# Two rows of an expert convolution at a time, from four combinations of its input rows

## The chip, the core and the metric

One core of a Trainium2 chip runs the whole program; the other cores are not used. The metric is the time of one execution on the device in microseconds (us); of several runs the median is given. PE is TensorE, ACT is ScalarE, DVE is VectorE, POOL is GpSimd, and SP is the engine that here only issues DMAs.

## What is computed

Four images of 64 channels and 56x56 pixels (float32) go through four layers in turn: a quantised 3x3 convolution (L0), a self-attention over the 3136 pixels (L1), a depthwise 3x3 convolution with a pointwise one behind it (L2), and a mixture of experts (L3). The change is in L3. For one image x3, cut to what matters:

```
logits = router_w @ mean(x3) + router_b          # 8 experts
gates, chosen = top 2 of softmax(logits), gates scaled to sum 1
out = silu(bn(conv1x1(x3, shared_w)))
for k in 0, 1:
    h = silu(bn1(conv3x3(x3, w1[chosen[k]])))    # 64 -> 128 channels, padding 1
    out += gates[k] * bn2(conv1x1(h, w2[chosen[k]]))   # 128 -> 64 channels
out += x3
```

## The kernel before

**Stages.** The program is a setup, and then for each image b in turn an attention stage (25 query tiles of 128 pixels) and an "image round" b. In round b the engines do, interleaved, L0 of image b+1, the depthwise and pointwise layers and the router of image b, and the expert convolutions of image b-1. So round 0 has no expert convolutions, rounds 1 and 2 have all three kinds of work, round 3 has no L0, and behind it stands a last stage with the expert convolutions of image 3 alone, called the tail here. During setup a round of the same build does L0 of image 0.

**Order.** Each engine runs its own list in order and waits on semaphores. A round is written as a loop over 72 numbered blocks; tables say what stands in which block. `MAINS` and `SUMS` place the 72 L0 steps of an image: a step is four matmuls into a pair of PSUM banks of a ring of two (`main_step`), rounding by ACT (`round_step`), clipping by DVE (`clip`) and a summing matmul (`sum_step`) some blocks later. `PLANS` gives the blocks of the depthwise taps (18 DVE instructions, `tap`), of the relu behind them, of the pointwise matmuls, of the router's small steps and of `weigh_expert`, which copies the weights of the two chosen experts out of `table`. Blocks up to `SPAN` (58) hold the L0 steps. When the four quarters of an L0 image are done, each goes through the projections for the next attention (`qk_step` on PE, two ACT and two DVE instructions each, in the same ring).

**The expert convolution.** The two halves of an image lie on partitions 0 to 63 and 64 to 127. Eight DMAs (`copy_x3`) copy x3 into two padded arrays in which the second 64 partitions hold the image moved by one pixel or by one row, so that a matmul over 128 partitions covers two of the nine taps. A unit is seven rows of both halves for one expert. It takes nine steps on PE (`ORDER`): four full steps for each half, and one in which the ninth tap of both halves runs on 64 partitions each. Each step has 392 columns in float32, and the two 64-wide halves of the output channels run beside each other. ACT applies silu straight from PSUM (`silu`), PE multiplies by w2 (`w2`, two matmuls side by side), and DVE adds up after both experts (`total`). There are eight units per image, and POOL has nothing to do in a round.

## Time and profile before

| | us |
|---|---|
| median of 3 runs | 1095.69 |
| lowest and highest | 1094.70 and 1099.49 |
| the profiled execution | 1099.43 |
| its span in the profile | 1097.5 |
| PE busy, of the span | 963.5 |
| ACT busy | 816.5 |
| DVE busy | 787.0 |
| POOL busy | 151.0 |

The span runs from the first to the last instruction that the profiler recorded; the 1.9 us between it and the execution's time lie around it. Busy times count instructions that move or compute data. The stages follow each other, so that each has its own limiting engine, and a share of the whole span says little; the sections below go by stage. The profiled execution lies 3.7 us above the median of the runs.

### The profile page before, as it was taken

To read this page: it belongs to the slowest core of one execution; us is meant where nothing else is said; L and a number is where in the kernel's file an instruction comes from. 1 tells how busy PE (TensorE), PEld (TensorE's weight loads), DVE (VectorE), ACT (ScalarE), POOL (GpSimd) and SP (SyncE) were. 2 spreads that over 40 slices of the span, in tenths; PEclk is the share of its full clock that TensorE was granted. 3 is DMA by queue.
4 is the path that set the end of the run, shared out by engine and by line. 5 is a ranking of instruction groups with operands and counts; after the bars stand their busy time and mean duration, and the time that the engine had idled before them with its cause. 6 is when DMAs were issued, how large, how long until landed. Compare 5 with 4: busy or idle time off the path is not lost.

```text
span 1097.5 us, 20461 instructions
## 1 busy us (share of the span) xinstructions
PE 963.5 (88%) x7128; PEld 402.9 (37%) x7128; DVE 787.0 (72%) x2006; ACT 816.5 (74%) x1971; POOL 151.0 (14%) x290
## 2 busy tenths in 40 slices
PE   0679699998777899998889899988889899999998
PEld 0336333333333233344443233344444333343333
DVE  7457699996866999968554999958554899965200
ACT  0477799997776899977775899976775899943311
POOL 0000045220000352210000352200000122210000
PEclk9979989998796899999999899999999899999999
DMA  7994006903435069022430668023420600002400
GB/s 240 288 317 125 20 1 239 289 1 87 132 107 124 1 210 305 14 69 77 122 77 9 129 230 268 1 54 86 128 76 9 130 1 1 2 2 56 96 15 15
DMA packets 97828, 113.98 MB, mean 104 GB/s; under 512 B 8430, under 2 KB 93950, under 8 KB 97726
## 3 DMA queue, kind: packets, MB, share of 16 engines
q1 hardware_dynamic: 95264, 109.79, 35.6%
q10 hardware_dynamic: 2462, 2.89, 0.8%
q8 instruction: 56, 0.92, 0.4%
q14 instruction: 46, 0.38, 0.1%
HBM read 51.12 MB, written 48.11 MB: 90 GB/s over the span
## 4 chain that ended last, share of the span: by engine, by line
ACT 37%; PE 34%; issue 15%; DVE 10%; DMA 1%; SPq 1%; POOL 0%; DVEq 0%; ACTq 0%; POOLq 0%
ACT probs L696 26%; PE acc L1018 12%; PE work L848 6%; ACT rounded L673 5%; PE acc L917 3%; DVE probs L1287 3%; PE acc L862 2%; ACT probs L680 2%; PE acc L1012 2%; PE acc L1034 2%; PE work L876 2%; ACT factor L701 2%; PE work L906 2%; DVE rounded L1238 1%; DVE dw_y L1332 1%
## 5 line engine op out<-in xcount | busy, mean ns | idle before, releaser
L696 ACT ACTIVATE probs<-work,neg_max 128x448 f32<-128x448 f32 (+1 forms) x700 | 434.6, 648 | 13.2 <-DVE neg_max L1254 13.2
L1254 DVE TENSOR_REDUCE neg_max<-work 128x1 f32<-128x448 f32 (+1 forms) x700 | 393.5, 616 | 8.2 <-PE work L906 8.2
L917 PE MATMUL acc<-probs,rounded 128*64 128x448 f32 (+3 forms) x1600 | 336.3, 502 | 2.3 <-POOL rounded L628 2.2
L673 ACT ACTIVATE rounded<-work 128x784 int16<-128x784 f32 x288 | 226.4, 819 | 95.3 <-PE work L848 89.3
L906 PE MATMUL work<-k,q 96*64 96x448 bf16 x1372 | 248.5, 381 | 21.2 <-ACT probs L696 9.7
L628 POOL TENSOR_TENSOR rounded<-v_bias,v_factor 128x256 f32<-128x256 f32 (+1 forms) x200 | 108.1, 561 | 816.5 <-DVE v_factor L1271 816.5
L848 PE MATMUL work<-front,w_lhs 96*64 96x392 bf16 x1152 | 161.6, 370 | 61.4 <-DVE probs L1287 22.5
L1238 DVE TENSOR_SCALAR rounded<-rounded 128x784 bf16<-128x784 int16 x288 | 101.8, 360 | 127.7 <-ACT rounded L673 126.7
L906 PEld LDWEIGHTS work<-k,q 96*64 96x64 bf16 x1372 | 78.5, 109 | 284.3 <-ACT probs L696 272.7
L696 ACT ACTIVATION_READ_ACCUMULATOR probs<-work,neg_max 128x1 f32 (+1 forms) x700 | 154.3, 220 | 0.0
L1018 PE MATMUL acc<-x_hv,chosen 128*64 128x392 f32 x768 | 153.0, 497 | 0.7 <-DVE x_pad L1319 0.6
L917 PEld LDWEIGHTS acc<-probs,rounded 128*64 128x64 f32 (+1 forms) x1600 | 117.2, 139 | 33.2 <-issue 8.3
L848 PEld LDWEIGHTS work<-front,w_lhs 96*64 96x64 bf16 x1152 | 63.7, 118 | 139.3 <-issue 48.0
L733 ACT ACTIVATE probs<-acc,chosen 128x392 f32<-128x392 f32 x64 | 43.2, 675 | 85.8 <-PE acc L1018 85.7
L862 PE MATMUL acc<-rounded,sel 128*64 128x392 bf16 x576 | 95.1, 367 | 4.8 <-DVE probs L1245 3.3
L1018 PEld LDWEIGHTS acc<-x_hv,chosen 128*64 128x64 f32 x768 | 55.8, 137 | 39.8 <-issue 31.4
L1332 DVE SCALAR_TENSOR_TENSOR dw_y<-x_pad,dw_w,dw_y 128x784 f32<-128x784 f32 x64 | 64.6, 1028 | 0.0
L1426 DVE SCALAR_TENSOR_TENSOR shared<-acc,b_gated,shared 128x392 f32<-128x392 f32 x16 | 9.8, 614 | 73.6 <-PE acc L1034 73.6
L862 PEld LDWEIGHTS acc<-rounded,sel 128*64 128x64 bf16 x576 | 36.4, 119 | 53.8 <-issue 26.8
L1287 DVE SCALAR_TENSOR_TENSOR probs<-work,qk_bias,probs 96x784 f32<-96x784 f32 x30 | 30.7, 1029 | 31.1 <-ACT probs L680 31.0
L680 ACT ACTIVATE probs<-work,qk_bias_m,part_mask 96x784 bf16<-96x784 f32 x30 | 29.8, 999 | 23.2 <-PE work L876 23.2
L1018 PE MATMUL acc<-front,chosen 128*64 128x392 f32 x256 | 45.3, 496 | 0.0
(193 smaller groups left out, 639.7 us busy)
## 6 DMA issues: line engine op xcount, KB each, us to landing
im2col<-parts SPq DMA_DIRECT2D x72, 609.0 KB, 7.7
front<-im2col SPq DMA_DIRECT2D x288, 152.2 KB, 2.8
x_hv<-x SPq DMA_DIRECT2D x24, 406.0 KB, 8.4
front<-x SPq DMA_DIRECT2D x8, 406.0 KB, 8.5
out<-shared SPq DMA_DIRECT2D x32, 98.0 KB, 2.2
xf<-in_x SPq DMA_DIRECT2D x6, 406.0 KB, 10.2
x_hv<-in_L_conv_w ACTq DMA_DIRECT2D x1, 2304.0 KB, 14.5
k<-in_L_conv_w ACTq DMA_DIRECT2D x1, 256.0 KB
```

The lines of the kernel that those rows point to most:

```text
L628: pool.tensor_tensor(v_scaled[0:rows, odd, lo:hi], vt, f, ALU.mult).then_inc(v_ready, 1)
L673: act.activation(rounded[:, m % RING], ring_banks(b, "main", m), ACT.Copy).then_inc(round_done, 1)
L696: act.activation(probs[0:rows, odd, u], work[0:rows, energy_bank(t % TURN, u), 0:KEYS], ACT.Exp, bias=neg_max[0:rows, odd, u:u + 1], accum ...
L848: mm = pe.matmul(out[C * half:C * half + C, h], w0_lhs[:, g, half, :], img[:, h, :, 0:W], start=True, stop=True)
L862: mm = pe.matmul(acc[C * h:C * h + C, l0_bank(b, s), 0:CH], sel[:], clipped[:, j % RING, h], start=(g == 0), stop=(g == NPAIR - 1))
L906: mm = pe.matmul(work[r:r + C, energy_bank(t % TURN, u), 0:KEYS], queries[:, t * P + r:t * P + r + C], rhs, start=True, stop=True)
L917: mm = pe.matmul(acc[C * h:C * h + C, s, 0:n], v_scaled[0:rows, odd, u, :], probs[0:rows, odd, u, at:at + n], start=(t == 0), stop=(t == N ...
L1018: mm = pe.matmul(acc[C * part:C * part + C, CONV_BANK + half, 0:CH], chosen[:, e % 2, ex, to:to + C], taps(src, slice(0, P), at, c + NSUB ...
L1238: dve.tensor_scalar(clipped[:, m % RING], rounded[:, m % RING], QMIN, QMAX, ALU.max, ALU.min)\
L1254: dve.tensor_reduce(neg_max[0:rows, t % 2, u:u + 1], work[0:rows, energy_bank(t % TURN, u), 0:KEYS], AX.X, ALU.max, negate=True).then_inc( ...
L1287: dve.scalar_tensor_tensor(out=rest[:, i % 2], in0=ring_banks(b, "qk", i)[0:QROWS], scalar=qk_bias[:, w:w + 1], in1=h1[:, i % 2], op0=ALU. ...
L1332: dve.scalar_tensor_tensor(out=dw_y[:, r0:r0 + n], in0=src, scalar=w, in1=dw_y[:, r0:r0 + n], op0=ALU.mult, op1=ALU.add).then_inc(tap_done, 1)
```

## The change

Two rows of the output are made together. With input rows d0 to d3 around a pair of output rows, four combinations are formed, called planes here: d0-d2, d1+d2, d2-d1 and d3-d1. Each plane is convolved along the row with three taps (plane 0 with the first row of the filter, plane 3 with the last, planes 1 and 2 with half of the sum of all rows, the middle one added or subtracted). If the results are m0 to m3, the two output rows are m0 + (m1 + m2) and m3 + (m1 - m2).

What takes the place of the old steps:

- **Setup**: DVE forms the combined filter rows (six instructions), and the weight table has six blocks of 128 columns per expert instead of five.
- **Planes**: SP copies two border rows of x3 (`halo_x3`), POOL forms the four planes (`plane`, one instruction each), and sixteen DMAs of half the size copy them (`copy_planes`). For images 0 to 2 this stands in the next attention, at query tiles 10 to 13; for image 3 it stands behind round 3.
- **A unit** is now four or three row pairs of both halves for one expert, 448 or 336 columns, eight units per image as before. PE takes six steps per unit (`ORDER`): four full ones, one for each plane, and two in which the third tap of two planes runs on 64 partitions each.
- **Behind the matmuls**: ACT copies m1 and m2 out of PSUM (`copy_sum`), POOL makes their sum and difference (`mix`), DVE adds m0 and m3 (`row_of_pair`), ACT applies silu once to both rows (896 or 672 columns), and `w2` and `total` follow as before.
- **Blocks**: rounds 1 to 3 have 48 blocks, with the L0 steps in the first 38. In rounds 1 and 2 the router's small matmuls go through the ring of PSUM banks, planes 0 and 3 use the banks of planes 1 and 2 again, and the ring of round 3 is one pair deep so that the planes of image 2 have four banks.
- **`weigh_expert`** moves out of rounds 0 to 2 to the query tiles 1 to 5 of the next attention. The first half of the shared product no longer waits for copies of x3.

The diff, cut to its core:

```diff
-ORDER = ((0, 0), (0, 1), (0, 2), (1, 0), (None, 4), (0, 3), (1, 1), (1, 2), (1, 3))
...
-BLOCKS = NPAIRS * BPP
...
-SPAN = 58
...
+PLANES = ((0, 2), (1, 2), (2, 1), (3, 1))
+PLANE_ORDER = (1, 2, 0, 3)
...
+UNIT_PAIRS, UNIT_AT = (4, 3, 4, 3), (0, 4, 7, 11)
...
+ORDER = ((1,), (1, 2), (2,), (0,), (0, 3), (3,))
+BPU = len(ORDER)
+BLOCKS = {b: STEPS if b < 1 else NUNITS * BPU for b in range(-1, B + 1)}
+SPAN = {b: 58 if b < 1 else 38 for b in range(-1, B)}
+LATE = {b: (5, 4, 3) if b < 1 else (3, 2, 2) for b in range(-1, B)}
...
-    Plan(tuple(1 + 6 * k // 5 for k in range(2 * KK)), 23, 24, 27, (29, 31), 40, 42, 44, 46, 48),
-    Plan(tuple(1 + 6 * k // 5 for k in range(2 * KK)), 23, 24, 27, (29, 31), 40, 42, 44, 46, 48),
-    Plan(tuple(1 + k // 2 for k in range(2 * KK)), 24, 25, 34, (37, 39), 46, 49, 51, 55, 57),
+    Plan(tuple(1 + 8 * k // 5 for k in range(2 * KK)), 29, 30, 32, (34, 35), 38, 40, 41, 43, 43),
+    Plan(tuple(1 + 8 * k // 5 for k in range(2 * KK)), 29, 30, 32, (34, 35), 38, 40, 41, 43, 43),
+    Plan(tuple(1 + 4 * k // 3 for k in range(2 * KK)), 25, 26, 29, (31, 33), 37, 39, 41, 43, 45),
...
-        items += [("shared", 0), ("shared", 1)]
-    for m in range(BLOCKS):
+        items.append(("shared", 0))
+    for m in range(BLOCKS[b]):
...
+        if delayed and m == 2:
+            items.append(("shared", 1))
+        if b in TINY_IN_RING and m == PLANS[b].cut0:
+            items.append(("tiny", 0))
+        if 0 <= b < B and m in PLANS[b].pw:
             items.append(("pw", PLANS[b].pw.index(m)))
+        if b in TINY_IN_RING:
+            items += [("tiny", 1 + i) for i, at in enumerate((PLANS[b].cut1, PLANS[b].logit, PLANS[b].gate)) if m == at]
...
+        def plane_bank(e, p):
+
+            if p in (1, 2):
+                return acc[:, CONV_BANK + p - 1]
+            return acc[:, CONV_BANK + p // 3] if e < B - 2 else work[:, 2 + p // 3]
...
+            def plane(e, k):
+
+                p = PLANE_ORDER[k]
+                i, j = PLANES[p]
+                if k == 0:
+                    pool.wait_ge(x3_halo_in, 32 * (e + 1))
+                one, other = (x3[:, e % 2, y:y + HROWS - 1:2, 1:1 + W] for y in (i, j))
+                pool.tensor_tensor(staged[k][:, :, 1:1 + W], one, other, ALU.add if p == 1 else ALU.subtract).then_inc(planes_made, 1)
+
+            def mix(e, k):
+
+                n, at = 2 * UNIT_PAIRS[k // TOPK] * W, e * NUNITS + k
+                pool.wait_ge(copy_done, 2 * at + 2)
+                if at > 1:
+                    pool.wait_ge(w2_mm, at - 1)
+                got = hidden[:, k % 2]
+                pool.tensor_tensor(got[:, 0:n], copied[:, 0, 0:n], copied[:, 1, 0:n], ALU.add)
+                pool.tensor_tensor(got[:, n:2 * n], copied[:, 0, 0:n], copied[:, 1, 0:n], ALU.subtract).then_inc(mix_done, 1)
+
...
+                    if b > 0 and PLANES_AT <= t < PLANES_AT + 4:
+                        plane(b - 1, t - PLANES_AT)
...
+                for k in range(NUNITS) if b > 0 else ():
+                    mix(b - 1, k)
+            for k in range(4):
+                plane(B - 1, k)
+            for k in range(NUNITS):
+                mix(B - 1, k)
...
+            def copy_sum(e, k, i):
+
+                n, at = 2 * UNIT_PAIRS[k // TOPK] * W, e * NUNITS + k
+                act.wait_ge(conv_mm, NCOPY * at + i + 1)
+                if at > 0 and i == 0:
+                    act.wait_ge(mix_done, at)
+                act.activation(copied[:, i, 0:n], plane_bank(e, 1 + i)[:, 0:n], ACT.Copy).then_inc(copy_done, 1)
+
+            def silu(e, k):
+                ex, n, at = k % TOPK, 4 * UNIT_PAIRS[k // TOPK] * W, e * NUNITS + k
+                act.wait_ge(pair_done, 2 * at + 2)
+                act.activation(hidden[:, k % 2, 0:n], hidden[:, k % 2, 0:n], ACT.Silu,
+                               bias=chosen_of(e)[:, ex, AT_BIAS:AT_BIAS + 1],
+                               scale=chosen_of(e)[:, ex, AT_SCALE:AT_SCALE + 1]).then_inc(silu_done, 1)
+
+            def expert_block(e, m):
+                k, n = divmod(m, BPU)
+                if n == 1 and k > 0:
+                    silu(e, k - 1)
+                if n in (2, 3):
+                    copy_sum(e, k, n - 2)
...
             def conv(e, m):
 
-                k, n = divmod(m, BPP)
...
+                k, i = divmod(m, BPU)
+                ex, r0, n = unit_of(k)
+                at, cols = e * NUNITS + k, 2 * n * W
...
+                    pe.wait_ge(gated_done, e + 1)
+                    pe.wait_ge(planes_in[0], 8 * 16 * (e + 1))
+                if m == 3:
+                    pe.wait_ge(planes_in[1], 8 * 16 * (e + 1))
+                if i < 2 and at > 0:
+                    if e < B - 2:
+                        pe.wait_ge(pair_done, 2 * at - 1 + i)
+                    else:
+                        pe.wait_ge(copy_done, 2 * at - 1 + i)
+                if i in (3, 4):
+                    if e < B - 2:
+                        pe.wait_ge(copy_done, 2 * at + i - 2)
+                    elif at > 0:
+                        pe.wait_ge(pair_done, 2 * at + i - 4)
...
+                            to = HID * (4 + i // 3) + C * part
+                            mm = pe.matmul(plane_bank(e, p)[C * part:C * part + C, 0:cols], w[rows, ex, to:to + C],
+                                           plane_rows(e, p, rows, 2 - h, r0, n), start=(p in (2, 3)), stop=(p in (0, 1)))
+                else:
+                    p, = ORDER[i]
+                    for part in range(2):
+                        to = HID * p + C * part
+                        mm = pe.matmul(plane_bank(e, p)[C * part:C * part + C, 0:cols], w[:, ex, to:to + C],
+                                       plane_rows(e, p, slice(0, P), 0, r0, n), start=(p in (0, 1)), stop=(p in (2, 3)))
+                if i in (1, 2, 4, 5):
                     mm.then_inc(conv_mm, 1)
...
+            def row_of_pair(e, k, i):
+
+                n, at = 2 * UNIT_PAIRS[k // TOPK] * W, e * NUNITS + k
+                dve.wait_ge(conv_mm, NCOPY * at + 3 + i)
+                dve.wait_ge(mix_done, at + 1)
+                got = hidden[:, k % 2, n * i:n * i + n]
+                dve.tensor_tensor(got, plane_bank(e, 3 * i)[:, 0:n], got, ALU.add).then_inc(pair_done, 1)
...
                 for t in range(NT):
+                    if b > 0 and t in (1, 2):
+                        weigh_expert(b - 1, t - 1, 0)
+                    if b > 0 and t in (3, 4):
+                        weigh_expert(b - 1, t - 3, 1)
+                    if b > 0 and t == 5:
+                        gate_biases(b - 1)
```

On POOL the program ended, before, with the last tiles of attention 3 (`L628` scales the values of a tile):

```order
L628 TENSOR_TENSOR rounded<-v_bias,v_factor 128x256
L628 TENSOR_TENSOR rounded<-v_bias,v_factor 128x192
L628 TENSOR_TENSOR rounded<-v_bias,v_factor 64x256
L628 TENSOR_TENSOR rounded<-v_bias,v_factor 64x192
L200 UNCONDITIONAL_BRANCH
```

Now the same engine's list has, between round 3 and the tail (`L725` and `L726` are the sum and the difference in `mix`, `L716` is `plane`; the first four rows belong to image 2's last unit and image 3, the last two to image 3's first unit):

```order
L725 TENSOR_TENSOR probs<-probs 128x336
L726 TENSOR_TENSOR probs<-probs 128x336
L716 TENSOR_TENSOR x_pad<-x 128x14x56 x2
L716 TENSOR_TENSOR dw_y<-x 128x14x56 x2
L725 TENSOR_TENSOR probs<-probs 128x448
L726 TENSOR_TENSOR probs<-probs 128x448
```

The planes of image 3 stand behind the last mixing of image 2, and their targets `x2_pad` and `dw_y` are copied from there by DMA.

On DVE the start of round 3 was, before (`L1316` and `L1319` end the attention, `L1329` and `L1332` are the taps):

```order
L1269 RECIPROCAL inv_denom<-denom 64x1
L1271 TENSOR_SCALAR v_factor<-factor,inv_denom 64x7
L1316 TENSOR_TENSOR x_pad<-acc,x_pad 128x24x56
L1319 TENSOR_TENSOR x_pad<-acc,x_pad 128x4x56
L1329 TENSOR_SCALAR dw_y<-x_pad,dw_w 128x784 x2
L1332 SCALAR_TENSOR_TENSOR dw_y<-x_pad,dw_w,dw_y 128x784 x16
```

and is now (`L1453` and `L1456` end the attention, `L1468` and `L1471` are the taps, `L1589` is `row_of_pair`):

```order
L1453 TENSOR_TENSOR x_pad<-acc,x_pad 128x24x56
L1456 TENSOR_TENSOR x_pad<-acc,x_pad 128x4x56
L1468 TENSOR_SCALAR dw_y<-x_pad,dw_w 128x14x56 x2
L1471 SCALAR_TENSOR_TENSOR dw_y<-x_pad,dw_w,dw_y 128x14x56
L1589 TENSOR_TENSOR probs<-work,probs 128x448
L1471 SCALAR_TENSOR_TENSOR dw_y<-x_pad,dw_w,dw_y 128x14x56
L1589 TENSOR_TENSOR probs<-work,probs 128x448
L1471 SCALAR_TENSOR_TENSOR dw_y<-x_pad,dw_w,dw_y 128x14x56 x4
```

The eighteen taps, which ran in one go, now have the additions of the expert units between them.

## Rows read from the trace of the kernel before

**Rows 1.** Windows, one per stage: window, length, busy us per engine, clock, DMA.

```profile
257.00:359.00 102.00, 77.75 (x622) 33.97 (x622) 71.45 (x161) 72.83 (x94) 0.00 (x0) 0.77 0.48 121
...
359.00:478.00 119.00, 114.57 (x743) 41.65 (x745) 110.16 (x300) 115.72 (x378) 40.49 (x70) 0.96 0.39 122
...
478.00:604.00 126.00, 111.51 (x996) 54.05 (x992) 77.28 (x168) 88.25 (x115) 0.00 (x0) 1.00 0.29 77
...
723.00:853.00 130.00, 113.65 (x998) 55.04 (x994) 77.83 (x169) 89.53 (x116) 0.00 (x0) 0.99 0.28 74
...
972.00:1036.00 64.00, 62.53 (x410) 24.40 (x410) 31.50 (x63) 21.05 (x29) 0.00 (x0) 1.00 0.29 63
...
1036.00:1097.50 61.50, 56.26 (x364) 21.38 (x356) 5.60 (x9) 12.66 (x18) 0.00 (x0) 0.97 0.07 17
```

**Rows 2.** Chain that ended last, round 3 and tail: start us, us, what.

```profile
982.87 0.66 PE acc L1034 x4
...
983.53 0.66 PE acc L1018 x4
...
984.19 0.82 PE acc L1012 x8
...
1061.01 4.76 PE acc L1018 x28
...
1067.91 4.76 PE acc L1018 x28
```

**Rows 3.** Instruction groups of round 1: form, count, busy us, mean ns, idle before.

```profile
L673 ACT ACTIVATE rounded<-work 128x784 int16<-128x784 f32 x70 | 55.6, 819 | 19.5 <-PE work L848 17.5 <-PE acc L862 1.8
...
L1238 DVE TENSOR_SCALAR rounded<-rounded 128x784 bf16<-128x784 int16 x72 | 25.8, 361 | 33.2 <-ACT rounded L673 32.7
...
L1332 DVE SCALAR_TENSOR_TENSOR dw_y<-x_pad,dw_w,dw_y 128x784 f32<-128x784 f32 x16 | 16.5, 1028 | 0.0
```

**Rows 4.** Instruction groups of the whole trace, forms apart.

```profile
L696 ACT ACTIVATE probs<-work,neg_max 128x448 f32<-128x448 f32 x672 | 417.4, 649 | 13.2 <-DVE neg_max L1254 13.2
...
L733 ACT ACTIVATE probs<-acc,chosen 128x392 f32<-128x392 f32 x64 | 43.2, 675 | 85.8 <-PE acc L1018 85.7
...
L707 ACT ACTIVATE dw_y<-dw_y,bn_bias,bn_scale 128x784 f32<-128x784 f32 x8 | 8.2, 1038 | 0.1
...
L1316 DVE TENSOR_TENSOR x_pad<-acc,x_pad 128x1344 f32<-128x1344 f32 x4 | 6.2, 1560 | 14.8 <-PE acc L917 14.8
...
L645 POOL TENSOR_TENSOR xf<-xf,parts 128x448 f32<-128x448 f32 x6 | 6.0, 1006 | 0.0
...
L645 POOL TENSOR_TENSOR xf<-xf,parts 128x336 f32<-128x336 f32 x6 | 4.8, 802 | 0.0
...
L1406 DVE TENSOR_SCALAR chosen<-table,stat 128x640 f32 x8 | 4.4, 554 | 3.1 <-issue 2.1 <-DVE gates L1397 0.9
...
L1319 DVE TENSOR_TENSOR x_pad<-acc,x_pad 128x224 f32<-128x224 f32 x4 | 1.5, 383 | 0.0
```

**Rows 5.** Windows of 4 us in round 0, attention 1 and round 3.

```profile
271.00:275.00 4.00, 3.70 (x36) 1.41 (x32) 3.61 (x8) 4.00 (x6) 0.00 (x0) 1.00 0.70 183
...
287.00:291.00 4.00, 3.56 (x22) 0.89 (x18) 2.45 (x6) 2.15 (x3) 0.00 (x0) 0.50 0.43 117
...
358.00:362.00 4.00, 1.80 (x10) 0.39 (x6) 4.00 (x8) 2.43 (x8) 0.00 (x0) 0.78 0.00 0
...
362.00:366.00 4.00, 3.56 (x14) 0.81 (x12) 3.90 (x12) 4.00 (x16) 0.65 (x2) 0.50 0.00 0
...
1012.00:1016.00 4.00, 4.00 (x28) 1.42 (x24) 0.54 (x3) 1.58 (x2) 0.00 (x0) 1.00 1.03 241
```

**Rows 6.** Waits in round 3: who waited for whom, us, times, longest.

```profile
DVE dw_y L1329 <- DMA x_pad<-x_pad: 3.7, 1, 3.7
```

**Rows 7.** DMA issues: count, KB each, median us from issue to landing.

```profile
x_hv<-x SPq DMA_DIRECT2D x24, 406.0 KB, 8.4
...
x_pad<-x_pad SPq DMA_DIRECT2D x8, 14.5 KB, 1.8
```

414 lines of the change are left out of this document (233 added, 181 removed).

## The prediction

> **What bounds the kernel now.** Read the windows by stage first [rows 1]. An attention stage has ACT busy for 115.7 of 119 us, DVE for 110.2 and PE for 114.6: three engines near their limit. Round 0, which has no expert convolutions, takes 102 us with no engine full (PE 77.8, ACT 72.8), so latencies between engines set it. Rounds 1 and 2 (126 and 130 us) have PE busy for 111.5 and 113.7, ACT for 88 to 90, DVE for 77 to 78. Round 3 and the tail (64 and 61.5 us, 125.5 together) are PE and little else: 62.5 and 56.3 busy. The chain of waits [rows 2] gives PE's prices: a full step of 392 columns is 0.66 us, a step on half the partitions 0.82, and a unit recurs after 1067.91 - 1061.01 = 6.90 us. For the prices of the new instructions come then the groups [rows 3, 4], short windows for clock and DMA rate [rows 5], and the waits and DMA issues [rows 6, 7].
>
> **Matmuls of the convolution.** 0.66/392 is 1.68 ns a column: 0.75 us for 448 columns, 0.57 for 336; the half step costs 0.16 more. A unit was eight full steps, one half step and w2. It becomes four full steps, two half steps and w2: 4 x 0.75 + 2 x 0.91 + 0.75 = 5.57 us, or 4.31 with 336 columns. An image has four of each: 39.5 us in place of 8 x 6.90 = 55.2. PE loses 15.7 us of work per image, 62.8 in all. The question is what of it comes through.
>
> **New work on the other engines, per image.** ACT loses 16 silus of 0.675 us (10.8) and gains 16 copies, 0.65 us for 448 columns by the exponentials of that width and some 0.55 for 336 (9.6), and eight silus on twice the columns at 1.04 (8.3) [rows 4]: +7.1. DVE gains 16 additions of a PSUM and an SBUF operand; 1344 columns take 1.56 us and 224 take 0.38 [rows 4], so 0.15 + 1.05 ns a column: 0.62 and 0.50, together +8.9. It loses `weigh_expert` in rounds 0 to 2: two multiplies of 0.55 and four short instructions of some 0.2, about 2 us. POOL gains 16 instructions of 1.01 and 0.80 us [rows 4], 14.5 us, and four planes of 784 columns, by the same two rows 1.8 ns a column more, so 1.62 us each. POOL idles in every round (0.00) [rows 1]. The DMAs carry the same bytes as before, in halves.
>
> **New waits.** `row_of_pair` waits for POOL; behind it in DVE's list stand clips, for which PE's summing steps wait, and in rounds 1 and 2 the next unit's steps wait for it too, as planes 0 and 3 use the banks of planes 1 and 2. The price is in the rounds' range. On SP `copy_planes` waits for tiles 10 to 13, some 48 to 67 us into an attention of 119; behind it stand the loads of the next L0. The planes' 3.3 MB take 14 us at 241 GB/s [rows 5], the loads some 12, so they end some 20 us early and I cost this at nothing; if that cover were gone, the first L0 step of the round would wait.
>
> **Rounds 1 and 2.** PE falls to 95.8, ACT rises to 95.4, DVE to 84. Best case: all of PE's 15.7 comes through and round 1 takes 110 us. Worst case: round 0 shows ACT idle for 29 of 102 us while L0 alone runs; if ACT's further 22.6 us (95.4 - 72.8) fill none of that, the round takes 124.6. The rows of round 0 show both behaviours: in one window ACT is busy for 4.00 of 4 us, in another, where the projections pass, for 2.15 [rows 5]. L0's rounding alone is 55.6 us of ACT, with 19.5 idle before it [rows 3]. I take the middle, 117: the copies fall partly into ACT's gaps, but they also stand ahead of the roundings in ACT's list, and a ring of two banks passes each delay back to PE. So -9 in round 1 and -10 in round 2: -19 (between -32 and -2). The router's steps sit later too, at blocks 38 to 43 of 48, where the last projections also pass; I count that within the range.
>
> **Round 3.** Set its clock to zero at the residual. DVE waits 3.7 us for the border rows [rows 6], so the taps begin at 5.6. Before, all 18 followed each other; now DVE has to get through 18 taps of 1.03 [rows 3], eight additions (4.5) and one total (about 1.25) before the taps end: at 29.8. PE, without waiting, would be through four units at 22 (start at 1.9, half of 39.5, less the w2 that comes later, 1.3 for the shared product). Its w2 needs silu, which needs the additions, so PE falls behind by some 8 us. The relu, the pointwise step, the router and their waits follow at 48 blocks instead of 72; I add 1 us. At the end the last unit needs copy, mixing, two additions and silu behind the third of its six steps: 0.55 + 1.6 + 1.0 + 0.95 and five hand-overs of 0.1 = 4.6 us, against 1.7 us of steps left: 2.9 more.
>
> **The tail.** POOL makes image 3's planes behind image 2's last mixing, in order; call its end M. The first plane is there at M + 1.6. A small DMA lands 1.8 us after issue [rows 7]; eight of 406 KB each moved at 241 GB/s with the DMA engines full [rows 5, 7], so a plane's 0.83 MB take 3.45 us. Two planes have landed at M + 1.6 + 1.8 + 6.9 = M + 10.3, four at M + 17.2. PE meanwhile has only the last w2 and half of the shared product, until M + 3.4: it stands for 7 us. Three steps and the other half of the shared product take it to M + 13.4, and it stands for 3.8 more. After 358 to 362, where PE was busy for 1.80 of 4 us, the granted clock is 0.50 of full, the lower of the two levels, for the next four [rows 5]; I add 1 us for that. (Image 2's last two stores now queue behind the planes on SP, and ACT's first silu and copies of the tail wait for them, until about when PE needs the copies: nothing, or 1 us.) From there on PE sets the pace again: copies, mixing, additions and silu of a unit end about 2.3 us into the next unit, before PE wants them.
> Round 3 and tail together: -31.4 + 9 + 2.9 + 10.8 + 1 = -7.7, say -7 (between -16 and +1).
>
> **Setup and attention.** Forming the combined filters is six DVE instructions of 768 columns (0.95 us each, 5.7), the table's copies are three more instructions and 128 more columns per expert (0.58 x 8 = 4.6), and PE has two more small transposes per expert. If all of DVE's 10.3 and PE's 3.4 stood on the path it would cost 14, if none, 0; setup resembles round 0, where no engine is full: I take +5. In attentions 1 to 3 `weigh_expert` adds 2.3 us of DVE at tiles 1 to 5, with DVE busy for 110.2 of 119 [rows 1]. At the first tiles the clock is at the lower level and PE the slowest [rows 5], which hides part: +1 each, +3 in all (0 to 7). POOL's planes there take as long as the splits of earlier tiles, beside which the tiles ran as fast.
>
> **The sum.** -19 - 7 + 5 + 3 = -18. Against the profiled execution of 1099.4 that is 1081.4. The median of the runs lies 3.7 below that execution, and the forecast is for the median: 1095.7 - 18 = 1078.
>
> **Rivals.**
> *Everything falls through in rounds 1 and 2.* If the engines' gaps take up ACT's and DVE's new work, the two rounds give 31.4; with -12 in round 3 and tail and +4 elsewhere, 1056. For it: ACT can be busy for 4.00 of 4 us [rows 5], and the convolution steps give PE work while it waits for the ring. Against it: PE and ACT would both have to be busy for 95 of 110 us, which no round shows.
> *No gain in the rounds.* ACT and the latencies set rounds 1 and 2, which give 2 us each: -4 - 7 + 8 gives 1093; with setup and attention at their upper bounds, 1106. For it: round 0 takes 102 us without a single convolution step. Against it: PE is the engine that is nearly full in round 1.
> *DVE and POOL hold each other up, and the kernel is slower.* In rounds 1 to 3 POOL's mixing meets taps (1.03 us) and clips (25.8 us per round) [rows 3] on DVE. If every mixing instruction holds DVE for its own length, each of rounds 1 and 2 gets 14.5 us and round 3 some 7 on the path: +36. At half of that (18 us) the gain is gone; at three quarters the time is 1105. For it: DVE would then be busy for 98 us of a round, more than ACT or PE. Against it: POOL beside DVE in the attentions shows no such delay, though DVE reads PSUM there, so the trace leaves this open.
> The Trainium skill, "SBUF — State Buffer", section "Who interferes with whom", says just this: GpSimd reads SBUF through the second port of VectorE, and an instruction of VectorE with two SBUF inputs, or in a two-port mode, and one of GpSimd that reads SBUF exclude each other for their whole length. By that rule the time would come out near 1105. The trace neither agrees nor contradicts, as POOL is at 0.00 in the rounds [rows 1].
> That the change does not do what it says is excluded by the order of PE's list, which has six steps per unit.
>
> **How the numbers follow.** Chances: the forecast 0.44 (its own range 1068 to 1088), all falls through 0.25, no gain in the rounds 0.18, mutual hold-up 0.13. A measurement of this kernel tells apart about 0.5%: faster means below 1090, slower above 1101. Faster: 0.44 + 0.25 + 0.01 = 0.70. Same: 0.13 of the third and 0.02 of the fourth, 0.15. Slower: 0.04 + 0.11 = 0.15. The range 1050 to 1101 leaves out some 0.06 below, and 0.14 above.
>
> **What would show it.** Rounds 1 and 2 at 117 and 120 us with ACT and PE both near 95; 110 would be the first rival, 124 the second. In round 3, w2 waiting for silu and silu for DVE, and convolution steps ending near 54 us after the residual. Between image 2 and image 3, PE idle twice, 7 and 4 us, with the planes' DMAs as the releaser; no such gap would make the tail 11 us shorter. Taps or mixings that are longer than 1.03 and 1.01 us, or idle time of DVE that ends with POOL, would show the hold-up. The forecast is wrong above all if ACT's copies cost L0 more, or less, than half of what PE saves.

## The result, and the profile after

The changed kernel takes 1123.97 us (median of 4 executions, 1122.9 to 1126.98); the kernel before, beside it on the same chip, takes 1097.59 (1094.7 to 1099.94). The ratio is 1.0246, with a 95% interval of 1.021 to 1.0282: 2.5% slower, where 1078 and a range up to 1101 had been forecast. The profiled execution has a span of 1125.2 us, 27.7 more than before.

The first view is again the windows by stage, now cut exactly where a stage starts (at the first residual, or at the first row maximum of an attention). Columns as in [rows 1].

```profile
0.00:141.00 141.00, 85.22 (x834) 47.89 (x834) 89.83 (x268) 74.73 (x92) 2.79 (x34) 0.92 0.65 193
141.00:260.70 119.70, 115.21 (x743) 41.93 (x743) 110.25 (x302) 114.44 (x377) 40.39 (x70) 0.95 0.39 122
260.70:366.60 105.90, 81.97 (x622) 36.24 (x622) 69.98 (x152) 72.94 (x94) 0.00 (x0) 0.72 0.32 85
366.60:487.80 121.20, 116.20 (x748) 42.14 (x748) 113.04 (x310) 116.49 (x378) 47.10 (x74) 0.95 0.51 148
487.80:619.80 132.00, 104.75 (x925) 47.10 (x921) 88.48 (x177) 92.91 (x123) 17.45 (x16) 0.96 0.28 74
...
740.70:873.60 132.90, 104.96 (x925) 46.44 (x921) 88.25 (x176) 94.28 (x124) 17.46 (x16) 0.95 0.27 73
...
994.50:1125.20 130.70, 102.34 (x631) 30.24 (x627) 60.81 (x99) 41.23 (x63) 42.37 (x36) 0.92 0.17 39
```

Against the kernel before, cut in the same way:

| stage | before | after | difference | forecast |
|---|---|---|---|---|
| setup | 137.4 | 141.0 | +3.6 | +5 |
| attention 0 to 3 together | 478.4 | 482.7 | +4.3 | +3 |
| round 0 | 102.1 | 105.9 | +3.8 | 0 |
| round 1 | 125.8 | 132.0 | +6.2 | -9 |
| round 2 | 128.8 | 132.9 | +4.1 | -10 |
| round 3 and tail | 125.0 | 130.7 | +5.7 | -7 |

The forecast missed by 45.7 us, 29.3 of them in rounds 1 and 2 and 12.7 in round 3 and the tail. In round 1 PE is now busy for 104.75 of 132 us where it had been busy for 111 of 126 [rows 1] and was forecast at 95.8: it has less to do, but not by as much as forecast, and stands longer, 27 us in place of 15. PE's granted clock in this round is 0.96, and was 1.00 [rows 1]. ACT (92.9) and DVE (88.5) came out near the 95 and 84 of the forecast. So no engine is full in these rounds, and they are longer all the same. The last instruction of L0's fourth quarter starts 111.6 us after the residual of round 1, and started 111.3 after it before: with less convolution work on PE it comes no sooner. From there to the round's end it is 20.4 us now, 14.5 before.

What PE stands for in round 1, from the waits (engine, line, waited for: us in total, times, longest):

```profile
PE acc L1132 <- DVE probs L1589: 5.7, 3, 4.7
PE work L955 <- DVE probs L1422: 4.2, 5, 1.0
PE acc L969 <- DVE probs L1380: 3.9, 2, 2.8
PE acc L1138 <- DVE probs L1589: 2.0, 2, 1.5
```

L1589 is `row_of_pair`, the addition of plane 0 or 3 that did not exist before: 7.7 us of waiting for it are new. The longest of these waits, in the timeline near the round's end (start us, length us, engine, line):

```profile
601.78 0.51 DVE L1589 TENSOR_TENSOR probs<-acc,probs 128x336 f32<-128x336 f32 x1
...
602.63 0.79 PE L1138 MATMUL acc<-planes,chosen 128*64 128x336 f32 x4
...
603.70 1.96 DVE L1422 SCALAR_TENSOR_TENSOR probs<-work,qk_bias,probs 96x784 f32<-96x784 f32 x2
...
605.73 0.97 DVE L1428 TENSOR_TENSOR k<-probs 96x784 bf16<-96x784 f32 x1
...
606.68 0.97 DVE L1428 TENSOR_TENSOR q<-probs 96x784 bf16<-96x784 f32 x1
...
607.57 0.49 DVE L1589 TENSOR_TENSOR probs<-acc,probs 128x336 f32<-128x336 f32 x1
...
608.12 1.40 PE L1132 MATMUL acc<-planes,chosen 64*64 64x336 f32 x8 [4.70 <-DVE probs L1589]
```

Unit 6's two additions are 6 us apart on DVE: between them stand the router's top-two chain and the last query and key parts. PE, in order, waits for the second, then goes on at the lower of the two clock levels (1.40 us for a step of 0.80; the granted clock from 608 to 620 us is 0.75 on the mean), and unit 7 with its whole chain comes behind that.

The end of round 3 and the start of the tail:

```profile
1053.67 1.25 DVE L1553 TENSOR_SCALAR rounded<-table,stat 128x768 f32 x1
1054.47 3.43 POOL L716 TENSOR_TENSOR x_pad<-x 128x784 f32<-128x784 f32 x2
1054.85 1.55 DVE L1555 TENSOR_SCALAR rounded<-table,gates 128x64 f32 x1
...
1056.76 1.16 DVE L1564 SCALAR_TENSOR_TENSOR b_gated<-rounded,gates,b_gated 128x1 f32<-128x1 f32 x1
...
1061.60 5.39 SPq L587 DMA_DIRECT2D front<-dw_y  x8
...
1067.03 2.53 SPq L594 DMA_DIRECT2D out<-shared  x4
...
1074.27 1.00 ACT L812 ACTIVATE shared<-work,vecs,bn_scale 128x784 f32<-128x784 f32 x1 [14.54 <-DMA out<-shared]
...
1075.33 2.88 PE L1103 MATMUL work<-x,sh_cut 64*64 64x392 f32 x8 [6.67 <-ACT shared L812]
...
1078.13 1.01 PE L1138 MATMUL work<-front,rounded 128*64 128x448 f32 x4
```

ACT's first silu of the tail waits 14.5 us until image 2's last two stores are out; SP issues them only behind the planes (1067.03), and PE waits for that silu (6.67). Above it, DVE's weighing of image 3's filters beside POOL's planes: an operation on one column takes 1.16 us.

Three groups of the changed kernel whose durations rose: the clips of round 1 and the taps of round 3 on DVE, and POOL's sums of both widths (form, count, busy us, mean ns). Below them, sums of 448 and of 336 columns in the tail, with nothing on DVE beside them (start us, length us).

```profile
L1373 DVE TENSOR_SCALAR rounded<-rounded 128x784 bf16<-128x784 int16 x72 | 28.8, 407 | 31.6 <-ACT rounded L760 31.0
...
L1471 DVE SCALAR_TENSOR_TENSOR dw_y<-x_pad,dw_w,dw_y 128x784 f32<-128x784 f32 x16 | 17.9, 1163 | 0.0
...
L725 POOL TENSOR_TENSOR probs<-probs 128x448 f32<-128x448 f32 (+1 forms) x32 | 35.4, 1108 | 311.3 <-ACT probs L821 284.9
...
1079.77 1.13 POOL L725 TENSOR_TENSOR probs<-probs 128x448 f32<-128x448 f32 x1 [18.22 <-ACT probs L821]
...
1095.58 0.90 POOL L725 TENSOR_TENSOR probs<-probs 128x336 f32<-128x336 f32 x1 [3.05 <-ACT probs L821]
```

A clip went from 361 to 407 ns and a tap of round 3 from 1028 to 1163 [rows 3]. The mixing, forecast at 1.01 and 0.80 us [rows 4], takes 1.11 on the mean of both widths; about half of that rise is there with DVE idle (1.13 and 0.90). The rest of it, the clips and the taps show that DVE and POOL do hold each other up; the experiments say what that costs.

### The profile page after: what moved, and what is told of

It reads as the page before. It is cut to its first block, busy times and chain, and to the rows that moved or that the text cites. A ratio compares the mean times of both kernels' runs of the same rounds, so it can differ in the third digit from the quotient of the medians.

```text
span 1125.2 us, 20340 instructions
## 1 busy us (share of the span) xinstructions
PE 941.6 (84%) x6904; PEld 375.7 (33%) x6904; DVE 845.9 (75%) x2094; ACT 835.8 (74%) x2003; POOL 248.4 (22%) x374
## 4 chain that ended last, share of the span: by engine, by line
ACT 33%; PE 24%; issue 19%; DVE 18%; POOL 2%; DMA 1%; SPq 1%; POOLq 0%; DVEq 0%; ACTq 0%
ACT probs L783 22%; PE work L955 6%; ACT rounded L760 5%; DVE neg_max L1389 4%; PE acc L969 3%; PE acc L1024 3%; DVE dw_y L1471 2%; DVE probs L1422 2%; PE acc L1138 2%; PE acc L1132 2%; PE work L983 2%; PE work L1013 2%; ACT probs L767 2%; ACT factor L788 1%; DVE probs L1589 1%
## 5 line engine op out<-in xcount | busy, mean ns | idle before, releaser
L1013 PE MATMUL work<-k,q 96*64 96x448 bf16 x1372 | 251.3, 384 | 21.7 <-ACT probs L783 9.1
L955 PE MATMUL work<-front,w_lhs 96*64 96x392 bf16 x1152 | 166.0, 374 | 65.4 <-DVE probs L1422 22.7
L1373 DVE TENSOR_SCALAR rounded<-rounded 128x784 bf16<-128x784 int16 x288 | 107.9, 383 | 126.2 <-ACT rounded L760 124.7
L969 PE MATMUL acc<-rounded,sel 128*64 128x392 bf16 x576 | 102.3, 376 | 7.7 <-DVE probs L1380 7.7
L725 POOL TENSOR_TENSOR probs<-probs 128x448 f32<-128x448 f32 (+1 forms) x32 | 35.4, 1108 | 311.3 <-ACT probs L821 284.9
L1138 PE MATMUL acc<-planes,chosen 128*64 128x448 f32 (+1 forms) x320 | 71.3, 524 | 4.1 <-DVE probs L1589 4.1
L1471 DVE SCALAR_TENSOR_TENSOR dw_y<-x_pad,dw_w,dw_y 128x784 f32<-128x784 f32 x64 | 67.3, 1061 | 0.0
L826 ACT ACTIVATE probs<-probs,chosen 128x896 f32<-128x896 f32 (+1 forms) x24 | 24.9, 1037 | 44.5 <-DVE probs L1589 44.5
L1589 DVE TENSOR_TENSOR probs<-work,probs 128x448 f32<-128x448 f32 (+1 forms) x32 | 17.2, 558 | 41.6 <-POOL probs L726 37.2
L1132 PE MATMUL acc<-planes,chosen 64*64 64x448 f32 (+1 forms) x320 | 36.8, 530 | 11.4 <-DVE probs L1589 11.4
```

Source lines behind the costliest of these rows:

```text
L955: mm = pe.matmul(out[C * half:C * half + C, h], w0_lhs[:, g, half, :], img[:, h, :, 0:W], start=True, stop=True)
L969: mm = pe.matmul(acc[C * h:C * h + C, l0_bank(b, s), 0:CH], sel[:], clipped[:, j % RING, h], start=(g == 0), stop=(g == NPAIR - 1))
L1013: mm = pe.matmul(work[r:r + C, energy_bank(t % TURN, u), 0:KEYS], queries[:, t * P + r:t * P + r + C], rhs, start=True, stop=True)
L1132: mm = pe.matmul(plane_bank(e, p)[C * part:C * part + C, 0:cols], w[rows, ex, to:to + C], plane_rows(e, p, rows, 2 - h, r0, n), start=(p i ...
L1138: mm = pe.matmul(plane_bank(e, p)[C * part:C * part + C, 0:cols], w[:, ex, to:to + C], plane_rows(e, p, slice(0, P), 0, r0, n), start=(p i ...
L1373: dve.tensor_scalar(clipped[:, m % RING], rounded[:, m % RING], QMIN, QMAX, ALU.max, ALU.min)\
```

## Experiments

Times are medians of 4 or more executions; the ratio is to the kernel before, run beside them. The edits are given in short, and the kernels are called e1 to e18. For comparison: the changed kernel's is 1.0246 [1.021, 1.0282]. Four kernels whose lists in rounds 1 and 2 are those of the changed kernel (it, and the first three below) have 130.7 to 132.8 and 131.4 to 133.0 us there, so a difference of under 2 us in one round says little.

### The tail: two queues

```diff
-    shared                              # ACT's first silu of image 3 waits for out_done
+    shared_of(e): xf for image 3        # no wait
```

> The changed kernel, with the shared branch of image 3 in a buffer of its own (that of the input rows, which is free by then), so that ACT's first silu of the tail no longer waits for image 2's last stores. Everything up to the residual of round 3 is as in the changed kernel. Theory 1 (the tail stands for the stores, which SP issues behind the planes, and then for the planes): the second half of the planes, issued between 1061.6 and 1067 us and landing 5.9 us later, is there near 1073, where PE's fourth step began at 1078.1: 5 us less, 1119. Theory 2 (the planes alone hold the tail): ACT's wait is hidden behind them, no change, 1124. Theory 3 (the stores alone): all of the gap from 1061.6 to 1079.8 but the planes' making goes, 12 us less or more, 1112.

Measured (e1): 1121.51 us, ratio 1.0231 [1.0214, 1.0248]; round 3 and tail 124.8. The wait that is left:

```profile
1074.45 0.97 PE L1143 MATMUL work<-front,rounded 128*64 128x448 f32 x4 [3.37 <-DMA front<-dw_y]
```

PE now waits for the second half of the planes, at 1074.45: theory 1. In the median the gain is within the intervals.

```diff
                 for k in range(NUNITS): mix(b - 1, k)
+                    if b == B - 1 and k in (5, 6): plane(b, 2*k - 10); plane(b, 2*k - 9)
-            for k in range(4): plane(B - 1, k)
```

> The changed kernel, with POOL making the four planes of image 3 behind the mixing of units 5 and 6 of image 2 (two and two), not behind unit 7. SP's list is the same, so the stores follow sooner too. Theory 1 (POOL's order makes the stall, of planes and stores both): the planes' DMAs end near the end of round 3, the stores land some 5 us behind the last total, PE's fourth step comes about 7 us earlier, and image 3's weighing on DVE, which the planes lengthened (1.55 us for 64 columns beside a plane), gets 2 to 3 us shorter: 1114. Theory 2 (the planes only change place: they hold the mixing of unit 6, and DVE's router chain, by as much): 1121 to 1124.

Measured (e2): 1116.41, ratio 1.0197 [1.0179, 1.0215]; round 3 and tail 122.3. Theory 1 in the main, with less gain than expected; theory 2 shows in part, as the next run's trace has it.

> Both edits: image 3's shared branch in a buffer of its own, and its planes made behind units 5 and 6 of image 2. Theory 1: no engine waits for a DMA in the tail, PE goes from the last w2 straight on; 12 to 14 us less than the changed kernel, 1110 to 1112, and the tail is then what I had priced without its two stalls. Theory 2 (the gap is of ACT, POOL and DVE handing units on, not of the DMAs): under 6 us less, 1118 or more.

Measured (e3, both edits): 1116.67, ratio 1.0183 [1.0162, 1.0204]; round 3 and tail 123.9. The two together give 7 us, not 12 to 14, the gain of the second alone. No DMA holds PE in this tail, and the stage is still only 1 us shorter than before. Part of the gain goes into another wait at the end of round 3: POOL's planes now stand beside the router's chain on DVE, two of its small instructions take 1.14 and 1.32 us, and PE waits 4.8 us for the gates (1.0 in the changed kernel).

```profile
1049.37 1.14 DVE L1532 TENSOR_SCALAR route<-route 1x8 f32<-1x8 f32 x1
...
1052.81 0.43 PE L1096 MATMUL acc<-route,ones_row 1*128 1x2 f32 x2 [4.82 <-DVE route L1537]
```

PE's price shows in its timeline of the tail, at the first step of a unit of 336 and of 448 columns and of the next one each:

```profile
1083.89 0.73 PE L1144 MATMUL acc<-front,rounded 128*64 128x336 f32 x4
...
1088.51 0.92 PE L1144 MATMUL acc<-front,rounded 128*64 128x448 f32 x4
...
1094.22 0.92 PE L1144 MATMUL acc<-front,rounded 128*64 128x448 f32 x4
...
1100.12 0.73 PE L1144 MATMUL acc<-front,rounded 128*64 128x336 f32 x4
```

With nothing in its way PE needs 4.62 us for a unit of 336 columns and 5.90 for one of 448, 42.1 per image, where the forecast had 4.31, 5.57 and 39.5.

### What the new work costs by its length

Three kernels with the changed kernel's lists and waits, each with one kind of new instruction cut to 8 columns (e4 mixing, e5 copies, e6 additions), and one with all three (e7).

```diff
-  pool.tensor_tensor(got[:, 0:n], copied[:, 0, 0:n], ...)          # e4, e7 (and the difference)
+  pool.tensor_tensor(got[:, 0:8], copied[:, 0, 0:8], ...)
-  act.activation(copied[:, i, 0:n], plane_bank(e, 1 + i)[:, 0:n])  # e5, e7
+  act.activation(copied[:, i, 0:8], plane_bank(e, 1 + i)[:, 0:8])
-  dve.tensor_tensor(got, plane_bank(e, 3 * i)[:, 0:n], got)        # e6, e7
+  dve.tensor_tensor(got[:, 0:8], plane_bank(e, 3 * i)[:, 0:8], got[:, 0:8])
```

> The changed kernel, with POOL's sum and difference formed for 8 columns only (the rest of the hidden rows stays as it was), all waits and all other instructions as they are. It prices the mixing: its duration in the chain of a unit and what it costs DVE beside it. Theory 1 (DVE and POOL hold each other up): 16 instructions of about 1 us go from each of rounds 1 and 2, and clips, taps and additions get back to their durations of before; each round falls by 10 us or more, round 3 and tail by 8: 1096 or less. Theory 2 (the lists of ACT and DVE, into which copies and additions are put, and banks that come free late, hold the rounds): rounds 1 and 2 fall by 1 to 3 us each, round 3 and tail by 4 to 6 (the mixing is in the chain at the end of round 3 and of the tail, and in DVE's waits): 1112 to 1118.

> The changed kernel, with ACT's copies of planes 1 and 2 made of 8 columns only (16 instructions of 0.43 to 0.55 us per image become short ones); all waits as they are; what the mixing then adds up is partly old data. It prices the copies in ACT's list. Theory 1 (my forecast's step: a copy costs the rounds half of its time, as it stands ahead of the roundings): rounds 1 and 2 fall by 3 to 5 us each. Theory 2 (ACT, busy for 93 of 132 us, takes them in its gaps; other waits set the rounds): 1 us or less each.

> The changed kernel, with DVE's additions of rows (two per unit) made of 8 columns only; all waits as they are; most of the hidden rows then keeps the mixed planes without planes 0 and 3. It prices the additions' length. Theory 1 (DVE's work counts): rounds 1 and 2 fall by 4 us or more each, round 3 and tail by 4. Theory 2 (it is their place in DVE's list that counts, behind clips, taps and the router's chain, and the wait for POOL): 1 to 2 us each, since the waits stay.

> The changed kernel, with copies, mixing and additions all made of 8 columns only; waits, order, matmuls and silus stay. What is left of ACT, DVE and POOL is less than in the kernel before (fewer silu instructions), and PE has its shorter list. Theory 1 (the new work of ACT, DVE and POOL eats PE's saving): rounds 1 and 2 fall to 120 us or less, below the 126 and 129 of before. Theory 2 (the order holds the rounds: 48 blocks in place of 72, additions on which the next unit's matmuls wait, the router's chain and the last projections at blocks 38 to 43): they stay at 126 or more, near or above the kernel before, though no engine has more to do than there.

| kernel | us | ratio | round 1 | round 2 | round 3 and tail |
|---|---|---|---|---|---|
| small mixing | 1113.51 | 1.0182 [1.015, 1.0215] | 130.1 | 129.2 | 121.9 |
| small copies | 1120.27 | 1.0198 [1.0181, 1.0215] | 131.9 | 132.3 | 126.9 |
| small additions | 1115.59 | 1.0163 [1.0144, 1.0182] | 129.0 | 130.9 | 124.1 |
| all small | 1105.20 | 1.0061 [1.0039, 1.0082] | 128.2 | 128.8 | 116.6 |

Windows of rounds 1 and 2 of the kernel with all three small:

```profile
487.40:615.60 128.20, 104.57 (x925) 47.51 (x921) 77.78 (x177) 87.90 (x123) 3.17 (x16) 0.96 0.29 76
...
736.60:865.40 128.80, 105.60 (x925) 47.44 (x921) 77.75 (x176) 89.35 (x124) 3.93 (x16) 0.95 0.28 75
```

ACT and DVE are busy there for what they were before the change (88 and 78 [rows 1]), and PE for less; still the rounds are no shorter than before. The length of the new work is 4 us of a round. The rest of what PE saved does not come through either, and PE's wait for unit 6's second addition is still there (4.4 us of round 1). That it is the order which keeps it is argued here from what is left; the edits of the order below test it. The copies, of which I had feared most, cost the rounds nothing that can be measured. In round 3 and tail it is otherwise: there the three lengths are 14 us.

### DVE and POOL by themselves

```diff
+            def spare_sum(e, k):                       # in the kernel before
+                pool.wait_ge(conv_mm, e * NCONV + 2 * k + 2)
+                for op in (ALU.add, ALU.subtract):
+                    pool.tensor_tensor(spare[:, 0], spare[:, 1], spare[:, 1], op)
```

> The kernel before, with nothing of the change but POOL's load: 16 additions of 392 columns of SBUF per expert image (the mean width of the mixing), two after each second convolution block, into words that nothing else uses; nobody waits for them but the next attention, long after. It measures the mutual hold-up of DVE and POOL by itself. Theory 1 (the rival of my forecast at its full price, 14.5 us per round 1 and 2 and 7 in round 3): 1134. Theory 2 (POOL lengthens what DVE does beside it, some 4 us of DVE per round as between the changed kernel and the one with small mixing, of which half or less is on the path): 4 to 8 us, 1100 to 1106. Theory 3 (no cost): 1097.

Measured (e9): 1103.10, ratio 1.0059 [1.0036, 1.0082]. Windows of rounds 1 and 2, and POOL's group in round 1:

```profile
475.80:601.60 125.80, 110.98 (x988) 53.60 (x980) 79.29 (x169) 86.97 (x114) 14.49 (x16) 1.00 0.29 77
...
722.00:850.80 128.80, 112.69 (x989) 54.32 (x980) 79.21 (x168) 88.26 (x115) 14.48 (x16) 0.99 0.28 75
...
L654 POOL TENSOR_TENSOR probs<-probs 128x392 f32<-128x392 f32 x16 | 14.5, 905 | 112.7 <-PE acc L1033 94.8 <-issue 17.3
```

POOL works 14.5 us per round, DVE's busy time rises by 1.7, and the rounds are as long as before, to the tenth; round 3 and tail are 2.2 longer (127.2). The hold-up is real but small: 4 to 9 us of the whole kernel by the interval. The rival that made it the cause (1105, or 1134 at its full price) is refuted for the order of before, and with 14.5 us of POOL per round where the changed kernel has 17.45. In the changed kernel DVE's busy time in round 1 falls from 88.5 to 84.0 us where the mixing is small, so there the mixing costs DVE 4.5 us; the kernel gains 7 us without it, its length in the chains included (e4).

The Trainium skill, "SBUF — State Buffer", section "Who interferes with whom", says that a VectorE instruction with two SBUF inputs, or in a two-port mode, and a GpSimd instruction that reads SBUF exclude each other for their whole length. The trace agrees on single instructions (1.16 us for one column beside a plane of 1.6 us, 0.22 without). From that it does not follow that POOL's time is added to DVE's: of e9's 14.5 us per round, 1.7 were.

### Order, one edit each

In rounds 1 and 2 unit 6's second addition ahead of the router's chain:

```diff
                 if n == 5:
                     row_of_pair(e, k, 0)
+                    if k == 6 and e < B - 2: row_of_pair(e, k, 1)   # and not at the next block
```

> The changed kernel, in which, in rounds 1 and 2, the second addition of unit 6 stands on DVE right behind its first, ahead of the router's top-two chain and of the last query and key parts, not behind them; nothing else moves. In round 1 of the changed kernel PE waited 4.7 us for this addition, and unit 7 came by so much later. Theory 1 (that place costs what PE waits there): each of the rounds 3 to 5 us shorter, 6 to 9 in all, 1115 to 1118. Theory 2 (the router's chain and the parts are only pushed back and hold the gate's matmul and the next attention instead): 0 to 2 us in all, 1122 to 1124.

Measured (e8): 1116.93, ratio 1.0185 [1.0159, 1.0211]; rounds 127.6 and 131.3. Theory 1 in round 1 (4.4 us); in round 2 the 1.6 us are within the spread. The wait falls from 5.7 to 1.0 us, and with it the granted clock of round 1 rises from 0.96 to 0.99 and PE's busy time falls from 104.75 to 102.25 us, so part of the gain is the clock's.

```diff
-    Plan(... 1 + 8 * k // 5 ..., 29, 30, 32, (34, 35), 38, 40, 41, 43, 43)
+    Plan(... 1 + 6 * k // 5 ..., 22, 23, 25, (27, 28), 31, 33, 34, 36, 36)   # e10
-    SPAN 38, LATE (3, 2, 2)
+    SPAN 42, LATE (4, 3, 2)                                                  # e11
```

> The changed kernel, with the depthwise taps of rounds 1 and 2 put one every 6/5 blocks instead of one every 8/5, and relu, pointwise step, both cuts, router and gate 7 blocks sooner (router at block 34 of 48, not 41). In the trace L0's fourth quarter ends 111.6 us after the residual in round 1 of the changed kernel and 111.3 before; behind it stand 20.4 us against 14.5, and the router's chain comes at 115 us against 85. Theory 1 (the router's chain behind L0's end is what lengthens the rounds): 14 to 16 us behind L0's end, rounds 1 and 2 some 5 us shorter each, 1113 to 1115. Theory 2 (the taps now stand in L0's way on DVE): L0's fourth quarter ends later by as much, 1121 to 1126.

> The changed kernel, with L0's steps of rounds 1 and 2 spread over 42 blocks of 48 instead of 38, and their sums 4, 3 and 2 blocks behind instead of 3, 2 and 2. Theory 1 (L0's own chain from step to step takes 95 to 110 us whatever stands between, so that conv steps left for behind its end are what is paid): L0 ends as late as now, within 3 us, and 10 to 13 us follow instead of 20.4; 4 to 8 us less per round, 1108 to 1116. Theory 2 (L0 is drawn out with the blocks): its fourth quarter ends some 8 us later and the rounds are as long as now, 1122 to 1126.

Measured: 1150.89 (e10), ratio 1.0476 [1.0458, 1.0493], rounds 144.2 and 146.0; and 1143.42 (e11), ratio 1.0416 [1.0399, 1.0434], rounds 137.8 and 140.8. Both second theories, and by far more than they said: the last instruction of L0's fourth quarter starts 126.2 and 125.6 us into round 1, not 111.6. Same instructions, same bytes: the place of some of them in in-order lists is worth 6 to 13 us a round. Why a sooner router delays L0 by as much as 15 us was not taken apart.

### Does PE's convolution work set the rounds?

```diff
-    acc[..., CONV_BANK + half, 0:CH],       taps(...)            # e13, kernel before
+    acc[..., CONV_BANK + half, 0:5 * W],    taps(...)[:, 0:5]    # images 0 and 1
-    plane_bank(e, p)[..., 0:cols],          plane_rows(...)      # e14, changed kernel
+    plane_bank(e, p)[..., 0:8],             plane_rows(...)[:, :, 0:1, 0:4]
```

> The kernel before, with the expert convolutions of images 0 and 1 (those of rounds 1 and 2) on 5 rows of 7, 280 columns of 392 (the other two rows of each chunk keep old values); order, waits, and all other instructions stay. So PE loses 28% of its 55 us of conv and w2 work per round, about what the change takes from it, and nothing is added anywhere. Theory 1 (in the order of before PE sets rounds 1 and 2): most of 14 us per round comes through, 112 to 115 us each, 1070 to 1075 in all. Theory 2 (L0's chain through ACT and DVE sets them, and conv work fills its gaps): 0 to 4 us per round, 1090 to 1097. Half and half, as I had forecast: 7 us each, 1083.

Measured (e13): 1086.69, ratio 0.9876 [0.9852, 0.9899].

```profile
478.00:598.50 120.50, 101.94 (x988) 54.10 (x980) 77.02 (x168) 87.93 (x115) 0.00 (x0) 0.97 0.31 80
...
717.60:841.00 123.40, 103.59 (x988) 54.88 (x980) 77.14 (x169) 89.25 (x116) 0.00 (x0) 0.96 0.30 78
```

The main group of the convolution in round 1, before and here:

```profile
L1018 PE MATMUL acc<-x_hv,chosen 128*64 128x392 f32 x256 | 52.7, 493 | 0.0
...
L1019 PE MATMUL acc<-x_hv,chosen 128*64 128x280 f32 x256 | 42.0, 410 | 0.0
```

With the steps on half the partitions (7.1 to 5.6 us) the convolution's rows lose 12.2 us, not the 14 expected, and PE's busy time falls by 9 (111 to 101.9), at a granted clock of 0.97 in place of 1.00. Of this, 5.3 and 5.4 us a round come through. So with the old order and no new work the half that I had taken is not far off. Theory 1 is out, and a round gives more than the 4 us of theory 2.

> The changed kernel, with the convolution matmuls of images 0 and 1 on 8 columns only; copies, mixing, additions, silus, w2 and all waits stay. PE loses some 33 us of its 105 busy us per round. Theory 1 (what is left of PE's work, 79% of the round, still sets it): rounds 1 and 2 near 105 to 112. Theory 2 (the chains in the lists of ACT and DVE set them): 122 or more each, and further savings of PE in this order would bring next to nothing.

Measured (e14): 1131.42, ratio 1.0282 [1.0251, 1.0313].

```profile
486.90:620.80 133.90, 95.89 (x925) 48.62 (x921) 89.51 (x176) 92.77 (x123) 17.44 (x16) 0.81 0.28 72
...
742.00:877.70 135.70, 101.28 (x925) 51.13 (x921) 89.61 (x176) 93.69 (x124) 17.43 (x16) 0.74 0.27 72
```

Theory 2 by its number, but both theories miss one thing. With the convolutions all but gone from PE, the rounds are no shorter than in the changed kernel (132.0 and 132.9). The granted clock falls from 0.96 and 0.95 to 0.81 and 0.74, and PE, with 29 us of convolution rows less in round 1 (43.7 to 14.7 by its groups), is busy for only 4 to 9 us less: much of what it saves in matmuls it loses in slower ones (L0's first group, with the same 280 matmuls, goes from 36.2 to 43.2 us). In this order less convolution work makes the rounds no shorter; whether it would with the clock kept up, this run can't say.

### The edits that helped, together

`e12_joined` has the free shared buffer, the sooner planes, sooner router, wider L0, and w2 two steps later in PE's list. `e15_kept_plan` has the plan of the changed kernel instead of the sooner router and the wider L0, and unit 6's addition first; `e16_denser` besides L0 over 36 blocks; `e17_loads_first` and `e18_denser_loads_first` are these two with SP's stores behind the tile loads.

> The changed kernel with all that helped by the traces: image 3's shared branch in a buffer of its own and its planes made sooner, the router's chain of rounds 1 and 2 7 blocks sooner, L0 over 42 blocks, and besides w2 of a unit two steps later in PE's list (at the sixth step of the next unit, not the fourth; the total moves with it), as PE stood 1.2 to 1.9 us before each w2 of round 3 for silu. Theory 1 (order was what ate the saving): rounds 1 and 2 at 120 to 123, round 3 and tail at 114 to 118, 1085 to 1095, below the kernel before. Theory 2 (the new work of ACT, DVE and POOL keeps what the order gives): rounds no shorter than 126, 1100 or more.

> The changed kernel with image 3's shared branch apart and its planes made sooner, unit 6's second addition of rounds 1 and 2 ahead of the router's chain, and w2 of a unit at the sixth step of the next one instead of the fourth; L0's spread and the router's place as in the changed kernel, since moving either made rounds 1 and 2 6 to 14 us longer. Round 3 and tail were 119.7 with these edits. If the gains add up: rounds 127 and 131 as with the addition ahead, round 3 and tail 120, 1105 to 1108. If w2's later place costs rounds 1 and 2 what it gives in round 3 (of the run that joined all, 135 per round, this is one of three edits): 1115.

> As the kernel with the kept plan, with L0's steps of rounds 1 and 2 over 36 blocks of 48 instead of 38. Over 42 blocks L0 ended 14 us later, so the blocks set its pace. Theory 1 (the fewer conv steps stand between L0's steps, the sooner it ends, and PE does the rest at its own speed): L0's end 3 to 5 us sooner, the rounds 1 to 3 us shorter than with the kept plan each. Theory 2 (38 is where the chains fit best, as 42 is worse): equal or longer by up to 5 us each.

> The kernel with the kept plan, in which, in rounds 1 and 2, SP issues the stores of the first two units pairs behind all loads of the next image's tiles, not between them. With w2 two steps later the totals are later too, and in its trace PE stood 0.9 us in round 1 and 3.8 in round 2 for tile loads that queue behind such stores. Theory 1 (the stores' place costs what PE waits there): 3 to 5 us less, 1104 to 1106. Theory 2 (PE would have waited for ACT or DVE there anyway): 1108 to 1110.

> The same with L0 over 36 blocks. With 36 blocks and the stores between the loads, rounds 1 and 2 were 140.6 and 143.2, and PE stood 5.5 and 6.8 us for tile loads there. Theory 1 (SP's order alone made the denser spread bad): 127 or less per round, 1104 or less in all. Theory 2 (38 blocks fit the lists of ACT and DVE, 36 don't): 134 or more per round, 1118 or more.

| kernel | us | ratio | round 1 | round 2 | round 3 and tail |
|---|---|---|---|---|---|
| e12 | 1121.44 | 1.0217 [1.02, 1.0234] | 135.0 | 135.0 | 119.7 |
| e15 | 1109.35 | 1.0075 [1.0046, 1.0104] | 127.8 | 132.3 | 119.9 |
| e16 | 1137.49 | 1.0343 [1.031, 1.0375] | 140.6 | 143.2 | 119.8 |
| e17 | 1107.63 | 1.0075 [1.0052, 1.0097] | 127.4 | 128.9 | 119.8 |
| e18 | 1122.36 | 1.0207 [1.0175, 1.0239] | 134.5 | 136.3 | 121.6 |

e12 carries the two edits that make the rounds longer by themselves, so it decides between none of its theories. The gains of e15 add up, about as expected; e16 is longer than both of its theories said, and e17 and e18 follow their second ones.

In e16 a wait of PE for a tile load came up in round 1, which SP had put behind a store:

```profile
PE work L961 <- DMA front<-im2col: 5.5, 1, 5.5
```

Taken away (e18), the denser spread is still worse than the kept one by 7 us per round, so SP's order was half of it and the lists the other. In e17 the same edit shortens round 2 of the profiled execution by 3.4 us, but the ratio is that of e15, so nothing is shown. Its windows of rounds 1 and 2, and of round 3 with the tail:

```profile
490.30:617.70 127.40, 102.58 (x925) 44.85 (x921) 88.24 (x177) 92.59 (x123) 17.47 (x16) 0.99 0.28 76
...
738.70:867.60 128.90, 104.14 (x925) 44.94 (x921) 88.29 (x177) 93.75 (x124) 17.46 (x16) 0.97 0.28 75
...
988.50:1108.30 119.80, 101.39 (x631) 31.24 (x627) 58.85 (x99) 41.64 (x63) 41.98 (x36) 0.93 0.19 42
```

This, the best order found, gets two thirds of the loss back. Its round 1 has a granted clock of 0.99 and PE busy for 102.6 us, 8 less than before, and is still no shorter than before; so the lower clock alone is not what takes the saving. It is still 0.75% slower than the kernel before: round 3 and tail are 5 us shorter than there, rounds 1 and 2 equal or longer by 2, and setup, attentions and round 0 keep what the change costs them.

## Why the prediction was wrong, step by step

**Rounds 1 and 2 (forecast -9 and -10, measured +6.2 and +4.1).** The step that failed is "I take the middle, 117", between 110 and 124.6. Both ends come from sums of busy time: PE's work, or round 0 plus ACT's further work. A round is neither. In the order of before the half was near: e13 gives 5.3 us of the 9 by which PE's busy time falls. It failed as it was carried over to the new order. There e7 shows that nothing comes through, even if the new work of ACT, DVE and POOL has next to no length; that length adds some 4 us. e8, e10, e11 and e15 to e18 show that the place of the same instructions in the lists moves a round by -5 to +13 us. Which hand-overs hold it at 127 us in the best order stays open. And the upper end was no bound: the new waits can make a round longer than both, and did. I had named the two waits: planes 0 and 3 in the banks of planes 1 and 2, and the router beside the last projections. But I put them "within the range" without a price. The first shows as 7.7 us of PE in round 1; 4.7 of these come from the second, the addition behind the router's chain, and round 1 gains 4.4 us without it (e8).

**The rival "no gain in the rounds"** came nearest: in the new order nothing of PE's saving comes through (in the old one about half of it does, e13). ACT's part in it is not borne out (e5), and its time, 1093 to 1106, was too low by what the order adds and by round 3. **Everything falls through** is refuted by e13. **DVE and POOL hold each other up** gave 1105, on the right side of no change, for a cause that is worth 9 us at most in the order of before (e9); with the mixing small the changed kernel gains 7, its length in the chains included (e4).

**PE's price of a unit.** 5.57 and 4.31 us were sized from one step's price per column; the trace has 5.90 and 4.62, so an image saves 13.1 us, not 15.7. PE's busy time in round 1 came out at 104.75 us, 9 above the forecast: 2.6 of them are this price, and a granted clock of 0.96 instead of 1.00 can be some 5 at most (an estimate, 0.04 of 132 us). The rest was not taken apart. So the best case of 110 us counted on more than PE gives.

**Round 3 (terms +9, +2.9) and tail (+10.8, +1).** The two pauses are there, but PE stands in the tail for 1.9 and 6.7 us, 8.6 in all, against 7 and 3.8, and the second half of the shared product, at the lower clock, takes 2.88 us, 1.54 in e3 (granted clocks 0.50 and 1.00): the size was nearly right, the releaser only in part. The planes hold PE for 3.4 us (e1); the long pause was the term "nothing, or 1 us", the stores that queue behind the planes on SP. Of the 12.7 us missed, by their lengths, 5.2 are PE's price in two images, 2.2 the 16 taps of round 3 at 1163 instead of 1028 ns, 2.9 image 3's weighing beside the planes (4.3 us of DVE where the same five instructions take 1.4 in e3). The rest I can't place. w2 waiting for silu, foreseen, is worth about 4 us: with w2 two steps later the stage falls from 123.9 to 119.8.

**Setup and attention** (+3.6 and +4.3 for +5 and +3) were right within 2 us. For the setup that may be luck: with the same lists it took 139.6 to 145.1 us in the other runs, and 133.4 to 137.4 in the old order, and none of its terms was tested. The reason given for the attentions, PE the slowest at their first tiles, does not stand in the row named: in 362 to 366 us ACT is busy for 4.00 of 4 and PE for 3.56 [rows 5]. **Round 0** got 3.8 longer, forecast 0; with the same lists it took 102.3 to 106.0 us in the other runs, the short ones at the higher granted clock (0.78 against 0.72). What lowers the clock there is open.

**New work.** ACT's copies were priced right and cost nothing in the rounds (e5), so the sign that the forecast named above all, their cost to L0, was not what failed. The mixing took 17.45 us of POOL in round 1 for 14.5: 8 x 1.13 + 8 x 0.90 = 16.2 are its own length, only the rest is DVE's doing.

## What to carry to other kernels

Where no engine is full over a stage, measure what a saving on the busiest one brings, by cutting that work to fewer columns in the kernel before. It is one run, and here it gives 5 us of the 12 that the convolution's rows lost. But that is the price in the old order, and it does not carry over to a new one. A rewrite that shortens one engine's list and puts more hand-overs into the others' must be priced by its waits in in-order lists, each with the instructions ahead of it; every transfer behind a moved DMA, the stores too, belongs to that.

## What was not expected of the hardware

A shorter list made PE's other matmuls slower: with the convolutions cut to 8 columns the granted clock of rounds 1 and 2 fell from 0.96 and 0.95 to 0.81 and 0.74, and PE's busy time by only 4 to 9 us; the rounds got no shorter. Here the matmul work that filled the gaps also kept up the clock of the rest. The second: a DVE instruction on one column takes 1.16 us beside a POOL addition of planes (0.22 without, in e3), and yet 14.5 us of POOL per round cost rounds 1 and 2 nothing in the kernel before.
